# Output projection two tiles ahead in the gather-and-sum stage

**Profiler page.** One profiled execution on the slowest core, in us unless ns is written; L12 is line 12 of the kernel. 1 busy time (PEld: TensorE's weight loads), 2 busy tenths in 40 slices (PEclk: granted clock), 3 DMA queues, 4 the chain that ended last, 5 costly groups with the idle time before them and its releaser, 6 DMA issues. The chain is left out here.

```text
span 2973.0 us, 37174 instructions
## 1 busy us (share of the span) xinstructions
PE 2357.0 (79%) x11883; PEld 1549.7 (52%) x11883; DVE 2115.4 (71%) x2698; ACT 1201.5 (40%) x1946; POOL 1700.0 (57%) x945
## 2 busy tenths in 40 slices
PE   6985999995999999997666777338867776885886
PEld 5763444442878777874224565225525533552553
DVE  5576677772555555554656666679989999999998
ACT  2110434343444444542212555335534444453443
POOL 0005730002777777775760234378878877887886
PEclk9995999997999999998778988669978987997999
DMA  6726346534888787886892332589858876976772
GB/s 246 243 107 145 83 117 157 140 100 159 266 260 264 260 268 261 258 269 229 290 314 91 114 139 96 171 267 228 229 165 226 218 202 184 245 227 160 224 202 70
DMA packets 312098, 586.71 MB, mean 197 GB/s; under 512 B 32098, under 2 KB 131698, under 8 KB 307107
## 3 DMA queue, kind: packets, MB, share of 16 engines
q1 hardware_dynamic: 281442, 514.47, 57.2%
q0 software_dynamic: 24672, 67.27, 7.9%
q10 hardware_dynamic: 5856, 3.41, 0.5%
HBM read 458.70 MB, written 126.22 MB: 197 GB/s over the span
## 5 line engine op out<-in xcount | busy, mean ns | idle before, releaser
L2044 POOL TENSOR_TENSOR scan_inp<-in_lo,in_hi 128x2048 f32<-128x2048 f32 x128 | 583.7, 4561 | 168.3 <-DVE scan_kept L2156 157.5
L2022 ACT ACTIVATE scan_decay<-in_lo,scan_a 128x512 f32<-128x512 f32 x512 | 351.5, 688 | 250.3 <-DVE scan_state L2156 187.4
L2076 PE MATMUL scan_ug_ps<-scan_xc,scan_tern_ug 128*128 128x256 f32 x2048 | 303.8, 306 | 131.2 <-DVE scan_h L2177 131.2
L2076 PEld LDWEIGHTS scan_ug_ps<-scan_xc,scan_tern_ug 128*128 128x128 f32 x2048 | 279.1, 208 | 197.5 <-issue 196.3
L993 POOL TENSOR_TENSOR moe_gu_lo<-moe_gu_in,moe_gu_hi 128x2048 fp32r<-128x2048 f32 x64 | 295.3, 4613 | 80.7 <-ACT moe_gu_hi L1083 80.6
L753 ACT ACTIVATE att_probs<-att_st_ps 128x1024 f32<-128x1024 f32 (+1 forms) x192 | 154.8, 810 | 303.1 <-PE att_st_ps L677 208.0
L2168 DVE TENSOR_TENSOR scan_out<-scan_state,in_hi 128x512 f32<-128x512 f32 x384 | 257.5, 670 | 3.1 <-ACT top_w L2000 1.9
L2156 DVE TENSOR_TENSOR_SCAN scan_state<-scan_decay,top_w,scan_inp 128x512 f32<-128x512 f32 x192 | 241.6, 1280 | 8.9 <-ACT scan_decay L2022 6.0
L983 POOL COPY moe_index<-moe_tokens_of 128x2 uint32 (+1 forms) x64 | 71.8, 1122 | 305.8 <-DVE moe_tokens_of L1117 305.8
L780 DVE TENSOR_REDUCE att_top<-att_s_ps 128x1 f32<-128x512 f32 (+3 forms) x256 | 147.9, 589 | 121.5 <-PE att_s_ps L658 65.6
L2156 DVE TENSOR_TENSOR_SCAN scan_state<-scan_decay,scan_inp 128x512 f32<-128x512 f32 x192 | 229.8, 1219 | 5.9
(11 more groups left out here) (260 smaller groups left out, 5490.3 us busy)
## 6 DMA issues: line engine op xcount, KB each, us to landing
scan_tern_ug<-tern SPq DMA_DIRECT2D x128, 512.0 KB, 6.9
moe_gu_in<-in_w_gate SPq DMA_DIRECT2D x64, 512.0 KB
moe_gu_in<-in_w_up SPq DMA_DIRECT2D x64, 512.0 KB
moe_d_in<-in_w_down SPq DMA_DIRECT2D x64, 512.0 KB, 3.5
y_rows<-moe_y SPq DMA_DIRECT2D x64, 512.0 KB, 5.5
in_lo<-m_dt SPq DMA_DIRECT2D x128, 256.0 KB, 6.0
in_lo<-m_u SPq DMA_DIRECT2D x128, 256.0 KB, 9.1
scan_tern_down<-tern SPq DMA_DIRECT2D x128, 256.0 KB, 5.7
```

The source lines that it names most:

```text
L2022: nc.scalar.activation(decay[:, Q % 2], dtb[:, d % 2, j], ACT.Exp, scale=a_sb[:, CG * d + j, g:g + 1]).then_inc(decay_done, 1)
L2044: nc.gpsimd.tensor_tensor(inp[:, k % 2], ub[:, d % 2], bc[:, (n * SG + g) % BCS, 0, :].unsqueeze(1).broadcast_to([P, CG, CH]), ALU.mult).t ...
L2076: mm = nc.tensor.matmul(ug_ps[:, which], tern_ug[:, F % 4, which, P * k:P * (k + 1)], xc[:, part, k, SUB * sub:SUB * (sub + 1)], start=(k ...
```

**Old kernel.**

- median time: 2973.21 us
- profiled execution, its time / its span: 2974.78 us / 2973.0 us
- whole span: PE, DVE, ACT, POOL busy: 79%, 71%, 40%, 57%
- the stage: about 1378 to 1598 us of the span
- additions (L1299), each: 752 ns, 128 of them
- gathers (L1234), each, and idle between two: 947 ns and 0.30 us, 128 of them
- gathers' wait for VectorE, whole stage: 1.5 us
- issue to landing of gathers issued after 1538 us: 3.6 / 5.0 / 11.0 us (min, median, max)
- DMA share in 1560 to 1596 us: 0.26, 105 GB/s

**Reference program.**

```python
x = x + attn(xn) @ Wo + bo + sum_k(top_w[k] * y[row_of[k]])
xn = layernorm(x)          # input of layer 1
```

**Change tried.** The projection gets four PSUM banks instead of two and runs two tiles ahead of the transposition instead of one. The store of the last chunk's transposed parts becomes two pieces for each part: the first three tiles, then the last one.

```diff
--- before.py
+++ after.py
@@ -1153,6 +1153,7 @@
 
     assert NC == KD
     BUFS = TPC
+    OBUFS, AHEAD = 4, 2
     with ExitStack() as ctx:
         sb = lambda name, shape, dt: ctx.enter_context(nc.sbuf_tensor(f"comb_{name}", shape, dt))
         sem = ctx.enter_context(semaphores(nc, "comb"))
@@ -1169,7 +1170,7 @@
         less_mean, squares, std, rstd = (sb(n, [P, 2], F32) for n in ("less_mean", "squares", "std", "rstd"))
         xn = sb("xn", [P, 2, D], F32)
         xT = [sb("xT_hi", [P, KD, CH], F32R), sb("xT_lo", [P, KD, CH], F32R)]
-        o_ps = ctx.enter_context(nc.psum_tensor("comb_o_ps", [P, 2, D], F32))
+        o_ps = ctx.enter_context(nc.psum_tensor("comb_o_ps", [P, OBUFS, D], F32))
         xT_ps = ctx.enter_context(nc.psum_tensor("comb_xT_ps", [P, 2, KD, P], F32))
         consts_loaded, next_loaded, next_hi_done, next_lo_done, fetching = (sem(n) for n in (
             "consts_loaded", "next_loaded", "next_hi_done", "next_lo_done", "fetching"))
@@ -1218,12 +1219,14 @@
                     for part, done in ((HI, hi_done), (LO, lo_done)):
                         sp.wait_ge(done, n)
                         sp.dma_start(xnT[part][c - 1], f32(turned_part(part, c - 1))).then_inc(parts_stored[part], 16)
-            for part, done in ((HI, hi_done), (LO, lo_done)):
-                sp.wait_ge(done, NT)
-                sp.dma_start(xnT[part][NC - 1], f32(xT[part][:, :, :])).then_inc(parts_stored[part], 16)
+            for first, tiles in ((0, TPC - 1), (TPC - 1, 1)):
+                cols = bass.ds(first * P, tiles * P)
+                for part, done in ((HI, hi_done), (LO, lo_done)):
+                    sp.wait_ge(done, NT - TPC + first + tiles)
+                    sp.dma_start(xnT[part][NC - 1][:, :, cols], f32(xT[part][:, :, cols])).then_inc(parts_stored[part], 16)
             for b in range(2):
                 sp.wait_ge(stored[b], 16 * (NT // 2))
-                sp.wait_ge(parts_stored[b], 16 * NC)
+                sp.wait_ge(parts_stored[b], 16 * (NC + 1))
 
         @block.gpsimd
         def _(pool):
@@ -1265,11 +1268,11 @@
         def _(pe):
             def project(n):
                 pe.wait_ge(in_loaded[n % BUFS], 32 * (n // BUFS + 1))
-                wait(pe, summed, (n - 2) * K + 1)
+                wait(pe, summed, (n - OBUFS) * K + 1)
                 for g in range(NG):
-                    nc.tensor.matmul(o_ps[:, n % 2, :], a_in[:, n % BUFS, g, :], w[:, g, :], start=(g == 0), stop=False)
-                nc.tensor.matmul(o_ps[:, n % 2, :], ones[:, :], bias[:, :], start=False, stop=False)
-                nc.tensor.matmul(o_ps[:, n % 2, :], ident[:, :], x_in[:, n % BUFS], start=False, stop=True).then_inc(o_ready, 1)
+                    nc.tensor.matmul(o_ps[:, n % OBUFS, :], a_in[:, n % BUFS, g, :], w[:, g, :], start=(g == 0), stop=False)
+                nc.tensor.matmul(o_ps[:, n % OBUFS, :], ones[:, :], bias[:, :], start=False, stop=False)
+                nc.tensor.matmul(o_ps[:, n % OBUFS, :], ident[:, :], x_in[:, n % BUFS], start=False, stop=True).then_inc(o_ready, 1)
 
             def turn(n):
                 pe.wait_ge(xn_done, n + 1)
@@ -1280,10 +1283,11 @@
 
             pe.wait_ge(consts_loaded, 48)
             pe.wait_ge(ones_set, 2)
-            project(0)
+            for n in range(AHEAD):
+                project(n)
             for n in range(NT):
-                if n + 1 < NT:
-                    project(n + 1)
+                if n + AHEAD < NT:
+                    project(n + AHEAD)
                 turn(n)
 
         @block.vector
@@ -1297,7 +1301,8 @@
                 else:
                     dve.wait_ge(summed, n * K + k)
                 nc.vector.scalar_tensor_tensor(total[:, b], yg[:, n % BUFS, k, :], top_w[:, n, k:k + 1],
-                                               o_ps[:, b, :] if k == 0 else total[:, b], ALU.mult, ALU.add).then_inc(summed, 1)
+                                               o_ps[:, n % OBUFS, :] if k == 0 else total[:, b], ALU.mult,
+                                               ALU.add).then_inc(summed, 1)
 
             def normalize(n):
                 b = n % 2
```

**Forecast.** The prediction took a TensorE and VectorE loop as the limit before, the gathers after. Its terms, 18.6 + 1.0 - 1.5, gave about 18 us gained: 2955 us, range 2949 to 2964.

**Outcome.** Run time went down by 0.65%.

The changed kernel takes 2954.66 us (median of 16 runs, 2948.53 to 2966.31), the kernel before 2972.74 us in the 16 runs beside it (2964.78 to 2987.06). The ratio is 0.9935, with a 95% interval of 0.992 to 0.995: 18.1 us by the medians, 19.3 us by the ratio.

What follows compares the result with a forecast made beforehand.

Steps and rivals of the forecast that it cites:

- 4 us idle goes: In the TensorE and VectorE loop: with a projection always finished ahead, the idle of about 4 us per tile disappears.
- the gathers then set the pace, and they do not get much quicker: In the stage after the change: POOL already issues gathers without waiting, and the DMA engines are 0.94 busy at 323 GB/s.
- tile 15 starts at 1560 instead of 1578.6, 18.6 us gained: At the last tile: it starts when its last gather lands, taken as 1560, gaining 18.6 us, all on the path.
- the landing at 1560 us: Last gather, issued at 1551.5: lands near 1556 to 1563, taken as 1560 because later stores now compete (1.3 MB, 4 us).
- The term for the last store: At the stage's end: three quarters of the chunk stored earlier, 256 KB per part left, counted as 1 us less.
- The fear that pieces in 512-byte runs would make the last store 3 us longer: At the last store: short runs lengthen it by 3 us; part of the opposing case of about 2976 us.
- The term for the single transposed buffer: At the transposed buffer's refill: it must wait for chunk 2's store with less time between, allowed 1.5 us of loss.
- The rival: DMA engines are the real limit: earlier stores delay last gathers by VectorE's gain; about 2976 us, no separate chance given.

**Why the prediction was right.**

**The main cause.** Before, TensorE did the next tile's projection only after it had transposed the previous tile, and VectorE normalized that tile in the middle of the current one. So the first addition of most tiles waited for: four additions and the normalization on VectorE, then the transposition and a whole projection on TensorE, together 7.5 to 9.2 us. The tiles came one per 12.3 us, and 48.0 us of VectorE's idle time in the stage were the gaps of this ring. With the order alone changed (two tiles ahead, still two banks, last store whole) the kernel took 2953.85 us instead of 2971.01, ratio 0.9952 (0.9933 to 0.997), and the time from the first addition of tile 0 to that of tile 15 fell from 184.3 to 167.3 us, as with the whole change. With four banks alone, one tile ahead, the kernel took 2972.73 us, ratio 1.0006, and that time was 183.8 us. The cause of the gain is the program order on TensorE. The Trainium skill, page "PSUM — Partial Sum Buffer", section "Engine vs sequencer instructions", says that matmuls start and complete in program order. The trace of the kernel before agrees: TensorE sat idle for 3.92 us before a transposition with the next projection behind it. The prediction's "4 us idle goes" holds for VectorE alone: TensorE waits for normalized tiles as before, 68.2 us over the stage instead of 69.6, but no projection that is wanted stands behind those waits.

**The step "the gathers then set the pace, and they do not get much quicker"** held. The issue of the gathers took 175.2 us after and 173.5 us before; VectorE's waits for them rose from 6.3 to 32.4 us. With seven gathers per tile instead of eight, the time from tile 0 to tile 15 shrank by 10.3 us in the changed kernel and by 2.9 us in the kernel before. By the timed runs the changed kernel gained only about 5 us from it, with overlapping intervals, and its longest waits were then for the single transposed buffer. Whether GpSimd or the DMA engines set the gathers' pace stays open. An estimate: 128 gathers at 0.95 us with 0.30 us between them make 160 of the 175 us, so most of it is GpSimd's own issuing.

**The step "tile 15 starts at 1560 instead of 1578.6, 18.6 us gained"** was right in its way and 1.6 us too large. The time from tile 0 to tile 15 got shorter by 17.0 us (184.3 to 167.3), with tile 15 at 1563.0 in a trace in which the stage began 1.2 us later. In the kernel before, the last gather landed at 1562.5 us, so VectorE was 16.1 us behind its data at tile 15, where the prediction counted about 20. The prediction had tile 15 of the changed kernel wait for its own gathers. It was tile 14 that waited for gathers, until 1553.5; then VectorE's own work, 9.4 us with a 2.28 us weight split in it, set when tile 15 began. The reason given for the landing at 1560 us, that stores which came later now compete with the last gather, was wrong too, though the last gather landed at 1559.5 us. It took 5.1 us from issue to landing; in the kernel before, where the stores of four transposed tiles were issued at 1549.6 and 1550.1 us, it took 11.0 us. Now the stores, issued at 1535 us, met the gathers of tile 14, the last of which took 9.3 us. That the landing time came out right is luck.

**The term for the last store, 1 us,** was too small: 2.6 us (6.7 to 4.1 us from VectorE's last instruction, the low part of the last tile, to the next stage), the same whether or not the projection ran ahead. The fear that pieces in 512-byte runs would make the last store 3 us longer was unfounded. The Trainium skill, page "DMA: Bandwidth & Descriptors", section "Specifications", puts the smallest transfer for line rate at 512 B or more. No run here changes the run length alone; in the trace the 256 KB piece in 512-byte runs landed in 2.8 us, and the 768 KB piece in runs of 1,536 bytes in 4.0 us.

**The term for the single transposed buffer, minus 1.5 us,** was a wait (the buffer holds four transposed tiles and is refilled only when their store has landed) that the prediction rightly foresaw and wrongly charged in full. Before its last refill VectorE stood for 8.8 us until that store had landed, and still the next tile had to wait 0.28 us more for its gathers, so the wait itself cost next to nothing. What the same stores cost by slowing those gathers was not tried by itself, nor was a second transposed buffer.

**The sum.** The prediction had 18.6 + 1.0 - 1.5, about 18 us. The trace has 17.0 + 2.6 = 19.6 us, and the runs 18.1 us by medians, 19.3 us by the ratio. The gain at the tiles was 1.6 us too large and that of the store 1.6 us too small; that these two cancel is luck, and the 1.5 us charged for the buffer remain. The rival, that earlier stores push the gathers back by as much as VectorE gains, was right in its mechanism and not in its size: the gathers of tile 14 landed later, but the last gather was issued 175.2 us after the first instead of 173.5, 1.7 us, and 17.0 us of gain were left.

**What to carry to other kernels.**

Before adding buffers, look at what stands ahead of the late work in its engine's own program. A wait placed before independent work holds that work up, however many buffers are free: here an offset of one tile in the program gave 17 us, while two more banks gave nothing. To forecast such a change, look how long the data of the last tile has lain there when its work begins. In the kernel before, the last gather landed at 1562.5 us (issued at 1551.5, 11.0 us to landing) and tile 15 began at 1578.6: a lag of 16.1 us, close to the 17.0 us that came back as time, while the idle gaps that went add up to 48 us. The lag is a guide and not a bound, since the last gather can land earlier or later once the stores move, as it did here. And a long wait is only worth its length if the instruction after it had everything else.

**What the runs showed of the hardware.**

The time from issue to landing of a store of the same size depended strongly on what else was under way. In the changed kernel the store of the high part of a chunk, 1 MB, landed in 12.9 us (median) in the middle of the stage, with the DMA engines 0.97 busy from 1535 to 1550 us. Before the change its like at the stage's end landed in 3.9 us, with no gathers and no loads beside it, only the store of the low part. So the size of the store alone does not explain the 12.9 us. The gathers, and the 1 MB load of weights issued 0.5 us ahead of it on the same queue, were both under way, and no run tells them apart.
